# Two graph layers on one core: SyncE's second-layer loads in another order, and the first layer's preparations rearranged

**Trace summary.** One profiled execution on the slowest core, in us unless ns is written; L12 is line 12 of the kernel. 1 busy time (PEld: TensorE's weight loads), 2 busy tenths in 40 slices (PEclk: granted clock), 3 DMA queues, 4 the chain that ended last, 5 costly groups with the idle time before them and its releaser, 6 DMA issues.

```text
span 882.7 us, 21208 instructions
## 1 busy us (share of the span) xinstructions
PE 722.2 (82%) x5170; PEld 431.4 (49%) x5171; DVE 736.8 (83%) x1659; ACT 681.1 (77%) x1148; POOL 35.2 (4%) x57
## 2 busy tenths in 40 slices
PE   1549999999999999946178878989887978989792
PEld 1526555555555555526145545545444544545451
DVE  5589999999999999996087978778787978779796
ACT  2279999999999999825087878678777867868770
POOL 2140000000000000102000000000000000000002
PEclk9999999999999999988579999999989999999997
DMA  3256767667766767515436465554646565565653
GB/s 114 69 175 231 247 225 241 237 223 243 239 222 227 251 230 231 191 48 159 126 105 179 138 181 152 152 159 136 182 114 181 134 167 152 138 178 139 176 141 94
DMA packets 97835, 152.88 MB, mean 173 GB/s; under 512 B 21016, under 2 KB 86749, under 8 KB 97810
## 3 DMA queue, kind: packets, MB, share of 16 engines
q1 hardware_dynamic: 95970, 146.96, 55.1%
q0 software_dynamic: 1840, 5.63, 2.3%
HBM read 93.33 MB, written 48.64 MB: 161 GB/s over the span
## 4 chain that ended last, share of the span: by engine, by line
PE 27%; DMA 10%; SPq 9%; DVE 7%; issue 5%; ACT 1%; ACTq 0%; DVEq 0%
PE ps L1281 20%; DMA hoh<-one_hots_kept 8%; PE ps L1270 5%; SPq L513 2%; SPq L502 2%; PE ps L1342 1%; SPq L526 1%; SPq L524 1%; DVE vst L1132 1%; DVE yq L1136 1%; DMA message_parts<-reg 1%; DVE reg L1167 1%; DVE vst L1054 1%; DMA raw<-in_edge_dram 1%; SPq L520 1%
## 5 line engine op out<-in xcount | busy, mean ns | idle before, releaser
L1281 PE MATMUL ps<-hoh,vst 125*128 125x392 f16 x3300 | 590.5, 335 | 71.7 <-DMA hoh<-one_hots_kept 51.4
L1281 PEld LDWEIGHTS ps<-hoh,vst 125*128 125x128 f16 x3300 | 313.4, 99 | 318.9 <-DMA hoh<-one_hots_kept 59.4
L742 ACT ACTIVATE habs<-iota_hi,nodes 125x392 f32<-125x392 f16 x594 | 343.4, 632 | 14.8 <-DVE nodes L1036 13.6
L752 ACT ACTIVATE hoh<-habs 125x784 f16<-125x784 f32 (+1 forms) x330 | 262.9, 797 | 22.1 <-PE ps L1281 22.1
L1048 DVE TENSOR_SCALAR hoh<-iota_hi,nodes 125x392 f16<-125x392 f16 x726 | 196.0, 317 | 3.5 <-ACT gparts L729 3.5
L1054 DVE TENSOR_TENSOR vst<-gparts,nodes 125x1280 f16<-125x1280 f16 x165 | 135.3, 820 | 0.0
L1054 DVE TENSOR_TENSOR vst<-mpart,nodes 125x1280 f16<-125x1280 f16 x165 | 135.0, 818 | 0.0
L1167 DVE TENSOR_TENSOR reg<-ps,reg 125x960 f32<-125x960 f32 x66 | 65.3, 990 | 80.8 <-ACT reg L765 80.2
L1270 PE MATMUL ps<-ywin,est 59*128 x825 | 76.4, 223 | 25.2 <-issue 25.1
L765 ACT COPY reg<-ps 125x960 f32<-125x960 f32 x66 | 53.6, 812 | 40.6 <-PE ps L1270 40.0
L1270 PEld LDWEIGHTS ps<-ywin,est 59*128 59x128 f16 x825 | 57.8, 94 | 55.3 <-issue 47.2
(11 more groups left out here) (174 smaller groups left out, 281.9 us busy)
## 6 DMA issues: line engine op xcount, KB each, us to landing
one_hots_kept<-hoh SPq DMA_DIRECT2D x165, 196.0 KB, 3.9
hoh<-one_hots_kept SPq DMA_DIRECT2D x165, 196.0 KB, 5.4
reg<-dst_scratch SPq DMA_DIRECT2D x35, 781.2 KB, 4.2
est<-eparts SPq DMA_DIRECT2D x105, 97.7 KB, 3.3
nodes<-nodes_kept SPq DMA_DIRECT2D x35, 212.5 KB, 3.7
raw<-in_edge_dram SPq DMA_DIRECT2D x36, 195.3 KB, 4.0
nodes_kept<-nodes SPq DMA_DIRECT2D x33, 212.5 KB, 4.3
efr<-in_edge_dram SPq DMA_DIRECT2D x35, 195.3 KB
```

Of the source, the lines that this page charges most:

```text
L742: ins = nc.scalar.activation(habs[:, c, a, :], iota_hi[:], ACT.Abs, bias=hi8[:, i, t:t + 1], scale=-1.0)
L752: nc.scalar.activation(hoh[:, k, first:first + m, :], habs[:, c, 0:m, :], ACT.Relu, bias=1.0, scale=-1.0).then_inc(z.hoh_act, 1)
L1281: ins = nc.tensor.matmul(acc, vst[:, k, a, g, :], hoh[:, k, a, :], start=False, stop=False, skip_group_check=True)
```

**Starting point.**

| What | us |
|---|---|
| time, median of 3 runs | 886.84 (885.7 to 889.88) |
| time of the profiled execution | 884.49 |
| span in its profile | 882.7 |
| busy over the span: PE, DVE, ACT, POOL | 722.2, 736.8, 681.1, 35.2 |

**Task.**

```python
# first layer: row = src, col = dst
messages = jnp.einsum('eu,ev,uvw->ew', x[row], x[col], W_tp)
out = jnp.zeros((x.shape[0], D)).at[row].add(messages)
x = _layernorm(x + out @ weight.T + bias, axis=-1)
# second layer
bond_mats = (edge_attr @ kernel + bias1).reshape(E, 16, 16)
msgs = jnp.einsum('eij,ej->ei', bond_mats, x[dst])
x = _layernorm(x + jax.ops.segment_sum(msgs, src, num_segments=3125), axis=-1)
```

**Modification.** SyncE's second-layer steps are put in another order. `load_kept` runs one block ahead, and its first loads stand ahead of the layer; edges and nodes of the block after next come first in a step, its masks and tables behind the first kept load, and raw features are loaded two rounds ahead. Masks of the first blocks no longer wait for the node table; only the tables do.

```diff
             def step1(b, n, u, i, left, ahead):
-                if i == 0:
-                    load_edges(n + 2, 2, u)
-                    load_raw(j + 1 if left >= U else 0, u + 1)
-                if i == 2:
-                    load_edges(n + 2, 1, u + 1)
-                if left >= 2:
-                    load_masks(b + 2, n + 2, (i + 2) % U)
-                    load_table(b + 2, (i + 2) % U)
+                load_edges(n + 2, (i + 2) % U, u if i == 0 else u + 1)
+                load_nodes(b + 2 if left >= 2 else 1 - left, n + 2, (i + 2) % U)
                 for k in range(NK):
-                    load_kept(b, n, k)
-                if i == 1:
-                    load_edges(n + 2, 0, u + 1)
-                load_nodes(b + 2 if left >= 2 else 1 - left, n + 2, (i + 2) % U)
+                    load_kept(b + 1 if left >= 1 else 0, n + 1, k)
+                    if k == 0 and left >= 2:
+                        load_masks(b + 2, n + 2, (i + 2) % U)
+                        load_table(b + 2, (i + 2) % U)
+                    if k == 1 and i == 1:
+                        load_raw(ahead, u + 2)
...
+            load_raw(1, 1)
+            for k in range(2):
+                load_kept(0, 0, k)
...
+            sp.wait_ge(s_yp, C // 2 + 1)
+            for k in range(2, NK):
+                load_kept(0, 0, k)
```

```diff
+            nc.vector.tensor_scalar(dmx[:, 0, :], ident[:], mx[:, 0:1], None, ALU.mult)
+            nc.vector.tensor_scalar(dmx[:, 1, :], ident[:], mx[:, 1:2], None, ALU.mult).then_inc(s_dmx, 1)
+            dve.wait_ge(s_dmxs, 1)
+            link(nc.vector.tensor_reduce(mxr[:], ps[:, 5, 0:256].rearrange("p (k n) -> p k n", k=2), AX.X, ALU.max))
...
-            nc.gpsimd.partition_all_reduce(mxa[:], mx[:], 128, ABSMAX).then_inc(s_mxa, 1)
-            nc.gpsimd.partition_all_reduce(spread2[:, 3:6], spread2[:, 0:3], 128, ABSMAX).then_inc(s_spreada, 1)
...
                 window_one_hot(0, r * NB, r * NJ, 0)
                 split_src(r * NB, r * NJ, 0)
+                masks(r * NB, r * NJ, 0)
                 window_one_hot(1, r * NB + 1, r * NJ, 1)
-                masks(r * NB, r * NJ, 0)
+                first_masks(r, link_in)
...
             pe.wait_ge(s_wt, 1)
+            weights(range(4))
+            pe.wait_ge(s_dmx, 1)
+            nc.tensor.matmul(ps[:, 5, 0:256], ones[:], dmx.rearrange("p k n -> p (k n)"), start=True, stop=True).then_inc(s_dmxs, 1)
+            weights(range(4, 8))
+            pe.wait_ge(s_diag, 1)
+            nc.tensor.matmul(ps[:, 4, 0:4 * NB], ones[0:NB, :], dfar.rearrange("p k n -> p (k n)"), start=True, stop=True
+                             ).then_inc(s_base, 1)
+            weights(range(8, C)).then_inc(s_wrep, 1)
```

```diff
+                next_pass(r, link_in)
                 least(r * NB * NG, 0)
                 lows(r * NB * NG, 0)
-                each_block(dve, r, step1)
-                next_pass(r, link_in)
-                make_masks(r + 1, mrows[1], link_in)
+                def last_steps(b, n, u, i, j, left):
+                    def between(k):
+                        if left == 2 and k == 0:
+                            dve.wait_ge(L[1].mask_out, r * 144 + 144)
+                            dve.sem_inc(s_dve_waits, 1)
+                            places(link_in)
+                        elif left == 2:
+                            mask_row(mrows[1][k - 1], k - 1, L[1].mask_made)
+                        elif left == 1:
+                            mask_row(mrows[1][4 + k], 4 + k, L[1].mask_made)
+                    step1(b, n, u, i, j, left, between if left in (1, 2) else None)
+                each_block(dve, r, last_steps)
```

More of the change, by code:

```diff
@@ L114, in bass_gnn_resnorm_two_layers @@
         colres = sb("colres", [64, WP], F32)
[L115 to L116 removed]
+        ones = sb("ones", [128, 128], F32)
+        far = sb("far", [NB, 4], F32)
         wnode = sb("wnode", [WIN, NB], F32)
@@ L411, in load_window @@
                 sp.dma_start(win[:, i, :], xtab_d[bass.ds(row, WIN), :]).then_inc(z.win_in[i], 16)
[L413 removed]
             load_src(0, 0, 0)
[L415 removed]
+            load_src(1, 1, 1)
+            sp.wait_ge(s_cast, 1)
+            sp.dma_start(dst16_d.rearrange("b e -> (b e)").rearrange("(p n) -> p n", p=MP), dst16).then_inc(s_d16, 16)
+            sp.wait_ge(s_low, 2)
+            sp.dma_start(lows_d.rearrange("k (p t) -> p k t", p=MP), low[:]).then_inc(s_lowd, 16)
             sp.wait_ge(s_lowd, 16)
             sp.dma_start(lowb[:], lows_d.rearrange("k (b t) -> b k t", b=NB)).then_inc(s_lowb, 16)
[L418 to L420 removed]
+            sp.wait_ge(s_d16, 16)
+            load_dst(0, 0, 0)
             sp.wait_ge(s_gp, 1)
@@ L457, in step0 @@
                                  hoh_rows[:, k, 0:KEPT[k], :].rearrange("p a n -> p (a n)")).then_inc(z.kept_out[k], 16)
+            for i in range(2):
+                load_features(i, i, i)
             for i in range(U):
@@ L552, in first1, with step1, each_block1 @@
                     load_masks(i, r * NB + i, i)
+                sp.wait_ge(s_ytabh, (C // 2 + 1) * 16)
+                sp.wait_ge(s_ytabl, (C // 2 + 1) * 16)
+                for i in range(2):
                     load_table(i, i)
-            def step1(b, n, u, i, j, left):
-                z = L[1]
-                if i == 0:
-                    load_edges(n + 2, 2, u)
-                    load_raw(j + 1 if left >= U else 0, u + 1)
-                if i == 2:
-                    load_edges(n + 2, 1, u + 1)
-                if left >= 2:
-                    load_masks(b + 2, n + 2, (i + 2) % U)
-                    load_table(b + 2, (i + 2) % U)
-                for k in range(NK):
-                    load_kept(b, n, k)
-                if i == 1:
-                    load_edges(n + 2, 0, u + 1)
-                load_nodes(b + 2 if left >= 2 else 1 - left, n + 2, (i + 2) % U)
+            def step1(b, n, u, i, left, ahead):
+                load_edges(n + 2, (i + 2) % U, u if i == 0 else u + 1)
+                load_nodes(b + 2 if left >= 2 else 1 - left, n + 2, (i + 2) % U)
+                for k in range(NK):
+                    load_kept(b + 1 if left >= 1 else 0, n + 1, k)
[4 more added lines that the diff above has]
+                        load_raw(ahead, u + 2)
+            def each_block1(r):
+                with sp.Fori(0, NJ - 2) as j:
+                    for i in range(U):
+                        step1(j * U + i, r * NB + j * U + i, r * NJ + j, i, NB, j + 2)
+                for j in range(NJ - 2, NJ):
+                    for i in range(U):
+                        step1(j * U + i, r * NB + j * U + i, r * NJ + j, i, NB - 1 - (j * U + i), j + 2 - NJ)
             def move_offsets(count):
@@ L598, in _ @@
                              ytab[:, row:row + rows, :, :].rearrange("p k n c -> p k (n c)")).then_inc(s_ytabh, 16)
+            sp.wait_ge(s_yp, C // 2 + 1)
+            for k in range(2, NK):
+                load_kept(0, 0, k)
             sp.wait_ge(s_ones, U * 16)
             sp.wait_ge(s_pats, 32)
-            sp.wait_ge(s_ytabh, (C // 2 + 1) * 16)
-            sp.wait_ge(s_ytabl, (C // 2 + 1) * 16)
             sp.wait_ge(s_ready1, 1)
-            over_passes(sp, L[1], first1, step1, last1)
             cnt = passes(sp, L[1])
-            sp.wait_ge(L[1].raw_in, cnt * (NJ * 48) + 48)
+            with sp.Fori(0, cnt) as r:
+                first1(r)
+                each_block1(r)
+                last1(r)
+            sp.wait_ge(L[1].raw_in, cnt * (NJ * 48) + 96)
             sp.sem_inc(s_sp_waits, 1)
@@ L611, in _ @@
                 sp.wait_ge(L[1].nodes_in[i], cnt * (NJ * 16) + 16)
+                sp.sem_inc(s_sp_waits, 1)
+            for k in range(NK):
+                sp.wait_ge(L[1].kept_in[k], cnt * (NB * 16) + 16)
                 sp.sem_inc(s_sp_waits, 1)
@@ L633, in _ @@
             nc.gpsimd.affine_select(out=ident[:], in_=ident[:], compare_op=ALU.not_equal, fill=1.0, base=0,
-                                    pattern=[[-1, 128]], channel_multiplier=1)
+                                    pattern=[[-1, 128]], channel_multiplier=1).then_inc(s_gp, 1)
+            nc.gpsimd.iota(pcol[:], [[0, 1]], base=0, channel_multiplier=1, allow_small_or_imprecise_dtypes=True)
+            nc.gpsimd.iota(iota_lo[:].rearrange("p (g l) w -> p g l w", g=2), [[0, 2], [1, LO], [0, 2]], base=0, channel_multiplier=0)
+            nc.gpsimd.iota(iota_hi[:], [[LO, HI]], base=0, channel_multiplier=0, allow_small_or_imprecise_dtypes=True)
             nc.gpsimd.affine_select(out=lo_of_p[:], in_=lo_of_p[:], compare_op=ALU.is_ge, fill=0.0, base=0,
                                     pattern=[[-C, LO]], channel_multiplier=1).then_inc(s_gp, 1)
-            pool.wait_ge(s_gp, 2)
+            pool.wait_ge(s_gp, 3)
             nc.gpsimd.affine_select(out=lo_of_p[:], in_=lo_of_p[:], compare_op=ALU.is_ge, fill=0.0, base=C - 1,
-                                    pattern=[[C, LO]], channel_multiplier=-1).then_inc(s_gp, 1)
```

(140 more changed lines are left out.)

50 lines of the change are left out of this document (19 added, 31 removed).

**Forecast.** TensorE was taken to set the second layer's pace, VectorE and ScalarE close behind; the first layer has all three over 95% busy. Gains of 28 + 14 + 8 + 5 = 55 us from 886.84 gave 832 us, range 806 to 862.

**Outcome.** Run time went up by 22.2%.

The kernel after takes 1084.43 us (median of 4 runs, 1079.53 to 1085.12) against 886.27 us before (884.26 to 889.88): 1.2218 times the time, 95% interval 1.2164 to 1.2273. It is 198 us slower.

What follows compares the result with a forecast made beforehand.

Steps and rivals of the forecast that it cites:

- The second layer, counted as 28 us gained: Second layer: one-hots a block ahead and raw two rounds ahead remove 28 of TensorE's 51.4 us wait for kept one-hots.
- little slack: Second layer: masks and tables leave after a block's first scatter, are needed before its fifth; priced at 2.5 us late at worst.
- the way to the other side: Second layer: masks and tables land 2.5 us late in 33 blocks, 82 us of new waits, ending at 891; slower 0.05.
- The mechanism behind the 28 us: Second layer: SyncE issues other loads ahead of the next one-hots each round; loading ahead takes most of TensorE's wait away.
- Preparations, counted as 14 us: Before the first layer: 19 us of VectorE's waits and slow subtract go, new work comes to VectorE; 14 us gained.
- Between the layers, counted as 8 us: Between the layers: first one-hots, issued at 438.25 and landing 10 us later, load early; tables and message chain remain; 8 us less.
- The end, counted as 5 us: At the end: masks of a pass that never comes, 865.07 to 872.61, cost about half when spread over last blocks; 5 us less.

**Why the prediction was wrong.**

The forecast was 832 us, 55 us faster; measured were 1084.43 us, 198 us slower. Main cause: SyncE's new order in the second layer ties the loads of masks, tables and edges to a step that TensorE finishes only with those loads. With SyncE's second-layer order alone put back, and all else of the change kept, the kernel took 867.6 us, so this order costs 217 us.

- **The second layer, counted as 28 us gained: the step that failed.** The prediction saw that masks and tables "leave only after a block's first scatter and are needed before its fifth" and judged this as "little slack". Three things were wrong in it. SyncE is held by the kept load of the block before (its last scatter) and then issues eight transfers in a row, so in a block of the kernel after the tables leave 6.3 us after that scatter, land 6.5 us later, and 2.2 us of issue follow: 15 us, where TensorE has 7.4 us of work up to that point. Next, the wait is not a slip that is made good: the scatter that releases SyncE stands behind the wait, so two of a round's three blocks take the time of this loop, 20.3 and 18.9 us. And edges moved a block later too, which was not considered: ScalarE waited 167.2 us for them, and in the third block the loop runs through them, ScalarE and VectorE and takes 21.1 us. A round of three blocks grew from 39 to 61 us, 7.3 us a block; the way to the other side had been priced at 2.5 us a block and left with a small chance.
- **How much each late load cost.** With masks and tables alone loaded a block earlier the kernel took 949.8 us, with edges alone 1048.2 (one run each), with all three 901.7. The single gains of 135 and 36 us make 171, and all three together gave 183. With the edges of two blocks in three also moved to the front of SyncE's step, ahead of the loads of kept one-hots, it took 836.6.
- **The mechanism behind the 28 us was right, under a condition that the change did not meet.** The forecast was that one-hots loaded a block ahead would take 28 of the 51.4 us that TensorE waits for them. In the kernel after this wait is gone, but there TensorE comes later for them. The fair test is the kernel of 836.6 us, where masks, tables and edges come in time too: the wait is 14.2 us, with the old order of loads 47.0, and the second layer takes 394.3 us instead of 422.5, 28 us less. Against the kernel before (417.2 us) it is 22.9 us less, so that 28 comes out again is partly chance.
- **Preparations, counted as 14 us: right in the mechanism, and worth 18.8.** VectorE starts the first layer's blocks at 35.10 instead of 53.77 us, and the layer's end moved from 370.28 to 351.46 us. The sum had put the cost of the new work on VectorE at about 5 us of the 19 removed; nearly the whole 19 came through.
- **Between the layers, counted as 8 us: 0.6.** The forecast took the 10 us landing of the first kept one-hots for the limit. They were ready early in the kernel after, but the tables, issued after the last store of the node table, then ended the wait: they landed at 417.4 us, and issue, edge matmuls and minima took 11.5 us from there to the first scatter, where 8 us of gain would have left 4. In the kernel before, TensorE had stood only 3.2 us for those one-hots, since edge matmuls and minima filled the rest of their landing.
- **The end, counted as 5 us: 7.6 there.** The forecast had the 7.5 us of mask work cost about half when spread over the last blocks, which would have been 3.8 us gained, not 5. With SyncE's order put back the second layer is 5.2 us longer than before, though, and the mask rows now stand within it. Of these 5.2 us, 2.7 had arisen by the edge matmuls at 801.31 us (817.54 in the kernel before), ahead of the mask work, which begins at 809.10; the next pass's offsets stand ahead of the layer's first scatter. So the mask rows can have taken back at most 2.6 us; where the other 2.7 come from is open, with one trace of each kernel.
- **Crowded transfers were not the cause.** A round of the kernel after moved 98 GB/s; one of the kernel of 836.6 us moved 169, with one-hots a block and raw features two rounds ahead alike.

The Trainium skill, DMA: Bandwidth & Descriptors, in the section on the anatomy of one DMA (there for DMAs from GpSimd), states that a semaphore wait of a transfer happens on the issuing sequencer before dispatch, not on the DMA engines. The trace agrees for SyncE: it issues nothing while it stands before the fifth kept load of a block, and that load is issued at 570.36 us, 0.23 us after the scatter that it waits for; all loads behind it in the program wait with it.

**What to carry to other kernels.**

When one load of a step is moved a block ahead in an in-order issue program, the step as a whole comes to stand one block later against the engine whose progress that load waits for; every other load in the step must be moved ahead by the same distance, or it comes a block late. It must not end up behind a load that is held, either: with all three loads a block earlier, moving the edges from behind the third kept load to the front of the step was worth another 65 us. Follow each load from what releases its issuer to the instruction that needs it, and see whether that instruction stands ahead of the releasing one of the next turn: if so it is a closed loop, and the sum of its latencies (19 to 21 us here) is the period, however little the engines have to do. Count in it the issues in front (0.3 to 0.7 us each here), the landing (3 to 8 us) and the time after landing.

**What the runs showed of the hardware.**

After the tables have landed, 2.04 to 2.28 us of issue pass before the first of 15 edge matmuls, in every such wait of the kernel after; in the program the loads of their 15 window offsets into TensorE's registers stand there. Where the tables are in time, most of this passes behind running matmuls: TensorE's idle time of that kind in the second layer is 3.6 us before and 142.2 us after, table waits included. No run took these loads away.

The loss carries a second one: standing 5.6 to 7.5 us before the edge matmuls, TensorE came back at the lower of its two clocks, 1.2 instead of 2.4 GHz (granted clock 0.50 from 585.0 to 590.4 us, behind the wait of 7.5 us). The ten matmuls of the scatter after this wait took 3.41 us instead of the 1.83 of a scatter at the higher clock, the granted clock of a round of the kernel after was 0.78 of full speed, and TensorE was busy for 40.18 us with work that took 34.80 in a round of before. The Trainium skill, TensorE: Matmul & The Clock Gate, in its first part, says that the throttled state is the default and activity releases it; the trace agrees, with a granted clock of 1.00 in the round that kept TensorE busy for 33.64 of 35 us.
